# Part of the one-hot products moved from VectorE to GpSimd, and one of fifteen PSUM units from ScalarE to VectorE, in a graph network's matrix build

## The chip, the cores and the metric

One NeuronCore of one Trainium2 chip runs the whole program. The metric is the device time of one execution in microseconds, as the median over several executions. A core has TensorE (PE, matrix products into PSUM), VectorE (DVE), ScalarE (ACT), GpSimd (POOL) and SyncE (SP, which here only issues DMAs). "PEld" in the rows is TensorE's weight load.

## The reference, cut to what matters

Four graph layers follow one another on 3125 nodes with 128 features and 103125 edges, each with a residual and a layer norm:

```python
agg = segment_sum(x[src], dst)                       # layers 0, 1 (twice, as a mean), 3
neigh = zeros.at[dst].add(norm[:, None] * h[src])    # layer 2, four times, with edge weights
```

The kernel does not gather rows per edge. It builds two dense node-by-node matrices once, the count matrix (how many edges run from one node to another, fp16) and the weight matrix (their summed weights, fp32), and every later aggregation is a product with one of them. The change touches only this build.

## The kernel before, in words

**Start (to about 56 us).** Edge records are gathered by destination, split into codes of the source node (`hi_c`, `lo_c`, the two digits of its number) and into two fp16 pieces of the weight (`w_c`, a higher and a lower one), each edge in a slot. TensorE turns the records (`record_rows`) into PSUM banks given by `record_bank`, and ScalarE copies them out (`record_columns`, semaphore `col_ok`). TensorE also turns the node rows (`turn_x`) and ScalarE copies those out (`take_x`, semaphore `xt0_ok`).

**Build (about 56 to 250 us).** The 25 chunks of 125 nodes are taken in `PAIRS` = 13 pairs; of the first pair only the second half has nodes. A pair has 126 positions T, and each position is a small product on TensorE: the one-hot of the high digit (64 slots by 128, `hot_hi`) times three matrices of 26 columns side by side, `hot_lo[:, 0]` (the one-hot of the low digit, `eq`), `[:, 1]` (the same times the higher weight piece) and `[:, 2]` (times the lower piece). The first gives counts, the other two add up to weights.

- VectorE makes these in three steps of 42 positions (`produce(q, u)`): a compare with `iota_lo` gives `eq` (1092 fp16 elements a partition, L816), a compare with `iota_hi` gives `hot_hi` (5376, L818), and one product gives both weighted matrices (2184, L822). Each step waits until TensorE has used the buffers of the pair before it.
- TensorE sums positions in `UNITS` = 15 units (u0 to u6 have 8 positions, u7 has 7, u8 to u14 have 9; L1723, 4 matmuls a position) into a ring of three PSUM slots of two banks each, so unit u needs the slot of unit u-3 emptied. Between units, at u3, u5, u9, u11 and u13, it puts ten matmuls of layer 0's aggregation with the pair before ("lump", `sum_counts`, L1696) into bank 7.
- ScalarE empties each unit in two copies (`leave`: counts L1274, weights L1275), and after u13 copies bank 7 out (`sum_out`, L1280). Semaphores `counts_out` and `weights_out` free the slot.
- SP stores the staged halves of the matrices to HBM (L467 to L477) when `weights_out` has come far enough.

TensorE's loop runs u8 to u14 of pair q and then u0 to u7 of pair q+1. So in the rows the order is: u8, lump, u9, u10, lump, u11, u12, lump, u13, u14, u0, u1, u2, lump, u3, u4, lump, u5, u6, u7, and again u8.

**Layers (250 to 1073 us).** The matrices are read back from HBM and multiplied (L1594, L1601). Nothing here is touched.

GpSimd has, between the start and the end of the build, one memset (L598) of a staging half that TensorE's first lump reads (`blank_ok`).

Of the kernel before, what the change touches and what calls it, by code (L numbers as in the profile page):

```python
# [23 lines left out]
F16 = mybir.dt.float16  # L24
# [10 lines left out]
NP = 125  # L35
# [13 lines left out]
UNITS = 15  # L49
# [6 lines left out]
STEPS = len(STEP_AT) - 1  # L56
SUM_BANK = 7
# [45 lines left out]
def build_program(nc, x, edge_pairs, edge_w, dst_blocks, edge_feats, w, out):  # L103

    ctx = ExitStack()
    with ctx:
# [177 lines left out]
        def record_bank(b, n):  # L284

            return ps[:, b % 4, 0:n * TPC] if b < 12 else ps[:, 6, (b - 12) * TPC:(b - 12 + n) * TPC]

        def first_bank(q, general):

            return 6 + q if q < 2 and not general else 2 + q % 2  # L290

# [35 lines left out]
        rows_in = sem("rows_in")  # L327
        wm_ok = sem("wm_ok")
# [70 lines left out]

        def by_mode(eng, fast, general):  # L400
# [12 lines left out]
        def _(sp):  # L413
# [48 lines left out]
            def fast_loads():  # L462
# [3 lines left out]
                sp.wait_ge(weights_out, UNITS + OUT_PAD)  # L466
# [4 lines left out]
                with sp.Fori(0, PAIRS // 2) as h:  # L471
                    for i, odd in enumerate((1, 0)):
                        for j, n in enumerate((UNITS_OF[0], UNITS)):
                            sp.wait_ge(weights_out, 2 * UNITS * h + UNITS * (i + 1) + n + OUT_PAD)
# [55 lines left out]
        def _(pool):  # L530
# [64 lines left out]
            def fast():  # L595

                pool.wait_ge(rec_ok, RECS)
                nc.gpsimd.memset(stg_c[0][:, 0], 0.0).then_inc(blank_ok, 1)  # L598
                pool.wait_ge(sums_ok, UNITS * PAIRS + SUMS_PAD)
# [65 lines left out]
        def _(dve):  # L665
# [136 lines left out]
            def produce(q, u, first=0):  # L802
# [11 lines left out]
                if not first:  # L814
                    dve.wait_ge(sums_ok, UNITS * q + UNITS_TO[u] - UNITS + SUMS_PAD)
                v.tensor_tensor(eq.rearrange("p t (a j) -> p t a j", j=2), numbers(iota_lo, n, LO),  # L816
                                code(lo_c[:, bass.ds(q, 1), t0:t0 + n, :], LO), ALU.is_equal).then_inc(eq_ok, 1)
                v.tensor_tensor(hot_hi[u][:, e, :].rearrange("p t (a j) -> p t a j", j=2), numbers(iota_hi, n, 128),  # L818
                                code(hi_c[:, bass.ds(q, 1), t0:t0 + n, :], 128), ALU.is_equal)
                dve.wait_ge(eq_ok, STEPS * q + u + 1)  # L820
                both = w_c[:, bass.ds(q, 1), t0:t0 + n, :, :].rearrange("p q t k j -> p (q t k) j")
# [229 lines left out]
            def fast():  # L1051
                dve.wait_ge(iotas, 1)
                dve.wait_ge(col_ok, 4)
# [94 lines left out]
        def _(act):  # L1148
# [106 lines left out]
            def fast():  # L1255

                def sums_of(u, weight):

                    bank, n = 2 * (u % SLOTS3), UNIT_AT[u + 1] - UNIT_AT[u]
                    src = ps[:, bank:bank + 2, 0:2 * LO * n].rearrange("p b (t m) -> p m b t", m=2 * LO)  # L1260
                    return src[:, LO * weight:LO * weight + NC]

                def leave(q, odd, u):

                    j = int(u >= UNITS_OF[0])
                    a, z = UNIT_AT[u] - TPC * j, UNIT_AT[u + 1] - TPC * j
                    by = int(z == TPC)

                    def halves(stg):

                        return stg[odd][:, j, :, by:by + NP - 1].rearrange("p k (h t) -> p k h t", h=2)[:, :, :, a - by:z - by]

                    act.wait_ge(sums_ok, UNITS * q + u + 1 + SUMS_PAD)
                    s.activation(halves(stg_c), sums_of(u, 0), ACT.Copy).then_inc(counts_out, 1)  # L1274
                    s.activation(halves(stg_w), sums_of(u, 1), ACT.Copy).then_inc(weights_out, 1)  # L1275
# [7 lines left out]
                def pair(q, odd, first=False):  # L1283
# [5 lines left out]
                    for u in range(NO_UNITS if first else 0, UNITS):  # L1289
                        leave(q, odd, u)  # L1290
# [81 lines left out]
        def _(pe):  # L1372
# [307 lines left out]
            def fast():  # L1680
# [21 lines left out]
                def chunk(q, odd):  # L1702
                    counts = (stg_all[0:NP, bass.ds((q + 1) % 2, 1), 0:STG_C // 2].bitcast(F16)
                              .rearrange("p a (j k t) -> p (a j) k t", j=2, k=NC))
                    for u in range(UNITS_OF[0], UNITS) if odd else range(0, UNITS_OF[0]):
                        if u == LUMP_AT[0]:
                            pe.wait_ge(counts_out, UNITS * q)
# [3 lines left out]
                        if u == NO_UNITS + 1:  # L1711
                            pe.wait_ge(col_ok, 12)
# [143 lines left out]
```

## Time and profile before

| what | us |
|---|---|
| median of three runs | 1073.33 (1070.99 to 1074.55) |
| the profiled execution, its own time | 1075.03 |
| its span, first to last instruction | 1073.2 |
| around the span | 1.83 |
| build, from the first unit product (60.23) to its last (about 249) | about 189 |

An engine's busy time is the time its instructions took; consecutive instructions of an engine overlap a little, so a step's cost is best read from the start of one row to the start of the next. "[0.33 <-PE ps L1723]" behind a row says that the engine sat idle for 0.33 us before it and that the release came from that instruction. In a chain row, "ACT" or "PE" is the engine on which the chain ran at that time.

### The profile page before, as it was taken

The page shows a single profiled execution, that of the slowest core. Times are in us where ns is not written, and L with a number is a line of the kernel's source. Part 1 is how long each engine was busy: PE and PEld are TensorE (multiplying, and loading weights), DVE is VectorE, ACT ScalarE, POOL GpSimd, SP SyncE. Part 2 cuts the span into 40 slices and gives each one's busy share as a digit, 9 for nine tenths or more (in the row PEclk, how much of TensorE's full clock was granted, in tenths as well). Part 3 has the DMA queues.
Part 4 walks back from the last instruction along what each step waited for, and adds up shares of the span by engine and source line. Part 5 has one row for each costly group of instructions (what it writes and reads, how often), then busy time and mean ns, then how long its engine had stood idle before and what let it go on. Part 6 is the DMA issues. An engine that isn't in the chain of part 4 may idle for free.

```text
span 1073.2 us, 24684 instructions
## 1 busy us (share of the span) xinstructions
PE 1000.5 (93%) x10246; PEld 595.3 (55%) x10246; DVE 510.1 (48%) x1033; ACT 283.4 (26%) x575; POOL 100.1 (9%) x122
## 2 busy tenths in 40 slices
PE   0379999999999999999999999999999999999997
PEld 0367777777546556444465444564445644447454
DVE  7889999993322244211242332242233434345344
ACT  0879999996200011100000000000000001112100
POOL 4610000003321200000000000000000000000100
PEclk9989999999999999999999999999999999999999
DMA  8326887889898847887669786598765897745951
GB/s 259 78 93 279 346 328 320 336 328 358 262 379 340 316 184 286 335 329 264 232 244 419 283 313 246 194 406 335 304 236 209 354 384 268 310 152 206 418 214 34
DMA packets 55970, 299.99 MB, mean 280 GB/s; under 512 B 7456, under 2 KB 10546, under 8 KB 52339
## 3 DMA queue, kind: packets, MB, share of 16 engines
q1 hardware_dynamic: 52576, 289.65, 70.1%
q0 software_dynamic: 3344, 9.67, 2.8%
q8 instruction: 32, 0.52, 0.2%
q14 instruction: 18, 0.15, 0.0%
HBM read 236.45 MB, written 62.86 MB: 279 GB/s over the span
## 4 chain that ended last, share of the span: by engine, by line
PE 88%; issue 3%; ACT 3%; POOL 2%; DVE 2%; DMA 1%; ACTq 0%; SPq 0%; DVEq 0%; POOLq 0%
PE ps L1601 49%; PE ps L1594 19%; PE ps L1696 7%; PE ps L1723 6%; PE ps L1513 2%; PE ps L1557 2%; PE ps L1544 2%; POOL arena L563 2%; ACT arena L1275 1%; ACT arena L1274 1%; DMA edge_table<-arena 1%; PE ps L1452 0%; DMA arena<-in_edge_w 0%; DMA arena<-edge_table,ptr 0%; PE ps L1739 0%
## 5 line engine op out<-in xcount | busy, mean ns | idle before, releaser
L1601 PE MATMUL ps<-arena 125*128 125x500 f32 (+2 forms) x700 | 267.8, 537 | 0.0
L1601 PE MATMUL ps<-arena,parts_even 125*128 125x500 f32 (+2 forms) x700 | 267.5, 537 | 0.0
L1601 PEld LDWEIGHTS ps<-arena,parts_even 125*128 125x128 f32 x700 | 130.5, 188 | 125.8 <-issue 111.3
L1601 PEld LDWEIGHTS ps<-arena 125*128 125x128 f32 x700 | 130.3, 188 | 124.8 <-issue 110.4
L978 DVE TENSOR_TENSOR arena<-ps,arena 128x500 f32<-128x500 f32 (+2 forms) x28 | 17.4, 623 | 296.8 <-PE ps L1601 296.8
L1359 ACT ACTIVATE arena<-arena,bcol 128x500 f32<-128x500 f32 (+2 forms) x28 | 18.7, 667 | 482.4 <-DVE arena L981 482.4
L1594 PE MATMUL ps<-arena 125*128 125x500 f16 (+3 forms) x700 | 137.3, 352 | 1.0 <-POOL arena L627 0.8
L1274 ACT ACTIVATE arena<-ps 128x450 f16<-128x450 f32 (+1 forms) x187 | 116.7, 624 | 13.2 <-PE ps L1723 13.2
L1723 PE MATMUL ps<-arena 64*128 64x52 f16 (+1 forms) x6300 | 98.1, 177 | 17.9 <-ACT arena L1275 14.3
L818 DVE TENSOR_TENSOR arena<-arena 128x5376 f16<-128x5376 f16 (+1 forms) x38 | 110.8, 2917 | 0.0
L1275 ACT ACTIVATE arena<-ps 128x450 f32<-128x450 f32 (+1 forms) x187 | 110.2, 589 | 0.0
L1723 PEld LDWEIGHTS ps<-arena 64*128 64x128 f16 x6300 | 87.6, 93 | 35.6 <-ACT arena L1275 17.4
L1594 PEld LDWEIGHTS ps<-arena 125*128 125x128 f16 (+1 forms) x700 | 66.8, 96 | 66.6 <-issue 1.5
L603 POOL DMA_INDIRECT arena<-in_edge_feats,ptr x25 | 23.6, 945 | 664.2 <-DVE S L1032 472.8
L1696 PE MATMUL ps<-arena,parts_even 125*128 x630 | 80.1, 273 | 2.9 <-issue 2.9
L1594 PE MATMUL ps<-arena,parts_even 125*128 125x500 f16 (+3 forms) x350 | 69.3, 352 | 0.0
L1696 PEld LDWEIGHTS ps<-arena,parts_even 125*128 125x128 f16 x630 | 56.1, 97 | 11.3 <-issue 3.2
L901 DVE SCALAR_TENSOR_TENSOR arena<-ps,inv_n,brow 125x128 f32<-125x128 f32 x50 | 14.2, 345 | 78.6 <-PE ps L1513 78.6
L1594 PEld LDWEIGHTS ps<-arena,parts_even 125*128 125x128 f16 (+1 forms) x350 | 33.5, 96 | 31.7 <-issue 0.5
L822 DVE TENSOR_TENSOR arena<-arena 128x2184 f16<-128x2184 f16 (+1 forms) x38 | 48.5, 1276 | 0.0
L1351 ACT ACTIVATE arena<-ps 128x500 f32<-128x500 f32 (+2 forms) x21 | 11.4, 542 | 104.7 <-PE ps L1594 104.7
L1364 ACT ACTIVATE std<-mv,eps_col 125x4 f32<-125x4 f32 (+2 forms) x21 | 6.2, 297 | 119.8 <-DVE mv L834 119.8
(189 smaller groups left out, 724.7 us busy)
## 6 DMA issues: line engine op xcount, KB each, us to landing
arena<-weight_mats SPq DMA_DIRECT2D x20, 3250.0 KB, 11.7
arena<-weight_mats SPq DMA_DIRECT2D x20, 3000.0 KB, 10.1
arena<-count_mats SPq DMA_DIRECT2D x15, 3125.0 KB, 17.7
weight_mats<-arena SPq DMA_DIRECT2D x25, 1562.5 KB, 8.0
count_mats<-arena SPq DMA_DIRECT2D x25, 781.2 KB, 3.7
arena<-weight_mats SPq DMA_DIRECT2D x4, 2437.5 KB, 8.7
arena<-weight_mats SPq DMA_DIRECT2D x4, 2250.0 KB, 8.0
arena<-count_mats SPq DMA_DIRECT2D x3, 2343.8 KB, 14.0
```

What stands on the lines that cost most here:

```text
L563: nc.gpsimd.indirect_dma_start(sdw[:, c].rearrange("p s t -> p (s t)"), None, table_v, bass.IndirectOffsetOnAxis(ptr3[:, c:c + 1], 1)).the ...
L603: nc.gpsimd.indirect_dma_start(attrs[c % 3].rearrange("p s t -> p (s t)"), None, feats_v, bass.IndirectOffsetOnAxis(ptr8[:, c:c + 1], 1)). ...
L818: v.tensor_tensor(hot_hi[u][:, e, :].rearrange("p t (a j) -> p t a j", j=2), numbers(iota_hi, n, 128), code(hi_c[:, bass.ds(q, 1), t0:t0 + ...
L822: v.tensor_tensor(hot_lo[u][:, 1:3, e, :].rearrange("p k t m -> p t k m"), eq.unsqueeze(2).to_broadcast([128, n, 2, LO]), both.unsqueeze(2 ...
L1274: s.activation(halves(stg_c), sums_of(u, 0), ACT.Copy).then_inc(counts_out, 1)
L1275: s.activation(halves(stg_w), sums_of(u, 1), ACT.Copy).then_inc(weights_out, 1)
L1513: ins = t.matmul(o, a, b[:, :], start=(i == 0 and not (general and r == 7)), stop=(i == len(terms) - 1), skip_group_check=(general and r = ...
L1544: t.matmul(ps[:, 4 + q % 2, 0:z - a], WT["L2_W"][:, :], XT[:, a:z], start=True, stop=True).then_inc(s2_done, 1)
L1594: ins = t.matmul(o, lhs, rhs, start=(not loop and k == 0 and j == 0), stop=(not loop and k == NC - 1 and j == 1))
L1601: ins = t.matmul(o, xs[:, k, :], rhs, start=(k == 0), stop=(k == NC - 1))
L1696: ins = t.matmul(o, parts_even[:, j, k, :], counts[:, :, k, :], start=(k == 0 and j == 0), stop=(k == NC - 1 and j == 1), skip_group_check ...
L1723: ins = t.matmul(ps[:, bank + j, o + (LO if a else 0):o + 2 * LO], hot_hi[step][rows, e, :], hot_lo[step][rows, a:z, e, :], start=(T == UN ...
```

## The change

- Of the three products of a step, VectorE now makes one (`hot_lo[:, 1]`), and GpSimd the lower weight product `hot_lo[:, 2]` (`second_weights`), released by the same `eq_ok` that VectorE's own product waits for; TensorE waits for it with a semaphore of its own (`lowest_ok`).
- VectorE's two compares take the row of numbers from PSUM (bank 6) in place of SBUF; two copies at the head of the build put them there, after `xt0_ok` says that the turned rows have left that bank. For this the last four records move from bank 6 to bank 7, and TensorE's wait for `col_ok` moves ahead of the lump at u9 and asks for all sixteen.
- Unit u10 of every pair is emptied by VectorE (`take_unit`), between step 0 and step 1 of the next pair, with its own semaphore (`unit_out`), for which TensorE waits ahead of u13. ScalarE's counts drop from 15 to 14 a pair in every wait.
- On GpSimd the memset of the staging half comes after the first, half-long lower product.

```diff
+        hi_numbers = ps[:, 6, 384:448].bitcast(F16)
+        lo_numbers = ps[:, 6, 448:448 + LO // 2].bitcast(F16)
...
-                sp.wait_ge(weights_out, UNITS + OUT_PAD)
+                sp.wait_ge(weights_out, ACT_UNITS + OUT_PAD)
...
+                def second_weights(q, u, first=0):
+                    t0, n = max(first, STEP_AT[u]), STEP_AT[u + 1] - max(first, STEP_AT[u])
+                    e = slice(t0 - STEP_AT[u], t0 - STEP_AT[u] + n)
+                    pool.wait_ge(eq_ok, STEPS * q + u + 1)
+                    nc.gpsimd.tensor_tensor(hot_lo[u][:, 2, e, :], hot_lo[u][:, 0, e, :],
+                                            w_c[:, q, t0:t0 + n, 1, 0].unsqueeze(2).to_broadcast([128, n, LO]),
+                                            ALU.mult).then_inc(lowest_ok, 1)
+                pool.sem_inc(lowest_ok, 1)
+                second_weights(0, 1, TPC)
                 pool.wait_ge(rec_ok, RECS)
                 nc.gpsimd.memset(stg_c[0][:, 0], 0.0).then_inc(blank_ok, 1)
+                second_weights(0, 2)
+                pool.wait_ge(col_ok, 16)
+                for q in range(1, PAIRS):
+                    for u in range(STEPS):
+                        second_weights(q, u)
...
-                v.tensor_tensor(eq.rearrange("p t (a j) -> p t a j", j=2), numbers(iota_lo, n, LO),
+                v.tensor_tensor(eq.rearrange("p t (a j) -> p t a j", j=2), numbers(lo_numbers, n, LO),
...
-                v.tensor_tensor(hot_hi[u][:, e, :].rearrange("p t (a j) -> p t a j", j=2), numbers(iota_hi, n, 128),
+                v.tensor_tensor(hot_hi[u][:, e, :].rearrange("p t (a j) -> p t a j", j=2), numbers(hi_numbers, n, 128),
...
-                v.tensor_tensor(hot_lo[u][:, 1:3, e, :].rearrange("p k t m -> p t k m"),
-                                eq.unsqueeze(2).to_broadcast([128, n, 2, LO]),
-                                both.unsqueeze(2).to_broadcast([128, 2 * n, LO // 2, 2]), ALU.mult).then_inc(hots_ok, 1)
+                v.tensor_tensor(hot_lo[u][:, 1, e, :].rearrange("p t (a j) -> p t a j", j=2),
+                                eq.rearrange("p t (a j) -> p t a j", j=2),
+                                code(w_c[:, bass.ds(q, 1), t0:t0 + n, 0, :], LO), ALU.mult).then_inc(hots_ok, 1)
...
                 dve.wait_ge(iotas, 1)
+                dve.wait_ge(xt0_ok, GROUPS)
+                v.tensor_copy(ps[:, 6, 384:448], at(116200, 128, [64]))
+                link(v.tensor_copy(ps[:, 6, 448:448 + LO // 2], at(116456, 128, [LO // 2])))
...
-                with dve.Fori(1, PAIRS) as q:
-                    for u in range(STEPS):
-                        produce(q, u)
+                def take_unit(q, odd):
+                    dve.wait_ge(sums_ok, UNITS * q + DVE_UNIT + 1 + SUMS_PAD)
+                    dve.wait_ge(mats_out[odd], 32 * q + (-16 if odd else MATS_PAD))
+                    dve.wait_ge(agg0_done, q + 1)
+                    v.tensor_copy(halves(stg_c[odd], DVE_UNIT), sums_of(DVE_UNIT, 0)).then_inc(unit_out, 1)
+                    v.tensor_copy(halves(stg_w[odd], DVE_UNIT), sums_of(DVE_UNIT, 1)).then_inc(unit_out, 1)
+                with dve.Fori(0, PAIRS // 2) as h:
+                    for odd in range(2):
+                        produce(2 * h + odd + 1, 0)
+                        take_unit(2 * h + odd, odd)
+                        produce(2 * h + odd + 1, 1)
+                        produce(2 * h + odd + 1, 2)
+                take_unit(PAIRS - 1, 0)
...
                     for u in range(NO_UNITS if first else 0, UNITS):
-                        leave(q, odd, u)
+                        if u != DVE_UNIT:
+                            leave(q, odd, u)
...
+                        if u == NO_UNITS + 1:
+                            pe.wait_ge(col_ok, 16)
                         if u in LUMP_AT:
...
-                        if u == NO_UNITS + 1:
-                            pe.wait_ge(col_ok, 12)
-                        pe.wait_ge(weights_out, UNITS * q + u - SLOTS3 + 1 + OUT_PAD)
+                        pe.wait_ge(weights_out, ACT_UNITS * q + units_of_act(u - SLOTS3 + 1) + OUT_PAD)
+                        if u - SLOTS3 == DVE_UNIT:
+                            pe.wait_ge(unit_out, 2 * q + 2)
...
                                 pe.wait_ge(hots_ok, STEPS * q + step + 1)
+                                pe.wait_ge(lowest_ok, STEPS * q + step + 1)
```

## Rows read from the trace of the kernel before

**Rows 1.** The page, busy time, share of the span and instructions of each engine.

```profile
PE 1000.5 (93%) x10246; PEld 595.3 (55%) x10246; DVE 510.1 (48%) x1033; ACT 283.4 (26%) x575; POOL 100.1 (9%) x122
```

**Rows 2.** Busy time by engine in a stretch inside the build (DMA share, GB/s last).

```profile
100.00:150.00 50.00, 45.51 (x1920) 38.72 (x1918) 49.02 (x33) 47.94 (x107) 0.00 (x0) 1.00 0.80 328
```

**Rows 3.** Chain of waits, 100 to 180 us: shares by line, then start, us, what.

```profile
by line: PE ps L1696 40.6%; PE ps L1723 35.0%; issue 9.7%; ACT arena L1275 7.2%; ACT arena L1274 5.3%; ACTq L1273 0.8%; ACT x_buf L1280 0.6%; ACTq L1280 0.4%; ACTq L1297 0.3%; ACTq L1287 0.1%; ACTq L1288 0.1%
...
140.36 0.62 PE ps L1723 x36
140.97 1.18 PE ps L1696 x10
142.16 1.00 PE ps L1723 x72
...
146.52 0.57 PE ps L1723 x36
...
149.43 0.56 PE ps L1723 x32
...
151.18 0.90 PE ps L1723 x64
...
153.26 0.52 PE ps L1723 x32
...
154.91 0.62 PE ps L1723 x36
```

**Rows 4.** ACT in order of time: start, us, what, idle before it.

```profile
55.10 1.74 ACT L1189 ACTIVATE XT<-ps 128x500 f32<-128x500 f32 x3 [0.25 <-PE ps L1389]
...
143.68 0.62 ACT L1274 ACTIVATE arena<-ps 128x450 f16<-128x450 f32 x1
...
144.93 0.61 ACT L1274 ACTIVATE arena<-ps 128x450 f16<-128x450 f32 x1 [0.19 <-PE ps L1723]
...
147.11 0.62 ACT L1274 ACTIVATE arena<-ps 128x450 f16<-128x450 f32 x1 [0.19 <-PE ps L1723]
...
153.80 0.58 ACT L1274 ACTIVATE arena<-ps 128x400 f16<-128x400 f32 x1 [0.17 <-PE ps L1723]
```

**Rows 5.** DVE in order of time, one step of the build.

```profile
139.37 0.73 DVE L816 TENSOR_TENSOR arena<-arena 128x1092 f16<-128x1092 f16 x1 [0.33 <-PE ps L1723]
140.01 2.95 DVE L818 TENSOR_TENSOR arena<-arena 128x5376 f16<-128x5376 f16 x1
142.88 1.29 DVE L822 TENSOR_TENSOR arena<-arena 128x2184 f16<-128x2184 f16 x1
144.09 0.72 DVE L816 TENSOR_TENSOR arena<-arena 128x1092 f16<-128x1092 f16 x1
```

**Rows 6.** POOL in order of time: the memset, and two-input operations after the build.

```profile
56.17 2.70 POOL L598 MEMSET arena<- 128x3125 f16 x1 [7.62 <-DVE mode L798]
...
259.61 1.16 POOL L635 TENSOR_TENSOR arena<-x_buf,arena 125x512 f16<-125x512 f32 x1
...
271.62 1.06 POOL L627 TENSOR_TENSOR arena<-arena 125x500 f16<-125x500 f16 x1
...
281.92 0.67 POOL L635 TENSOR_TENSOR arena<-x_buf,arena 125x256 f16<-125x256 f32 x1
```

**Rows 7.** DVE in order of time: two operations with one input in PSUM.

```profile
268.81 0.69 DVE L1008 TENSOR_TENSOR arena<-ps,brow 125x512 f32<-125x512 f32 x1 [0.74 <-PE ps L1513]
...
271.94 0.56 DVE L1008 TENSOR_TENSOR arena<-ps,brow 125x384 f32<-125x384 f32 x1 [0.26 <-PE ps L1513]
```

**Rows 8.** Chain of waits, 50 to 100 us (the head of the build).

```profile
57.04 0.44 DVE arena L816
...
64.36 0.46 PE ps L1723 x24
...
68.19 0.57 PE ps L1723 x36
...
75.70 2.89 issue
```

More of the change, by code:

```diff
@@ L56 @@
 STEPS = len(STEP_AT) - 1
+DVE_UNIT = 10
+ACT_UNITS = UNITS - 1
 SUM_BANK = 7
@@ L284, in record_bank @@
         def record_bank(b, n):
-            return ps[:, b % 4, 0:n * TPC] if b < 12 else ps[:, 6, (b - 12) * TPC:(b - 12 + n) * TPC]
+            return ps[:, b % 4, 0:n * TPC] if b < 12 else ps[:, SUM_BANK, (b - 12) * TPC:(b - 12 + n) * TPC]
         def first_bank(q, general):
             return 6 + q if q < 2 and not general else 2 + q % 2
+        hi_numbers = ps[:, 6, 384:448].bitcast(F16)
+        lo_numbers = ps[:, 6, 448:448 + LO // 2].bitcast(F16)
         consts = sem("consts")
@@ L327, in build_program @@
         rows_in = sem("rows_in")
+        lowest_ok = sem("lowest_ok")
+        unit_out = sem("unit_out")
         wm_ok = sem("wm_ok")
@@ L398, in build_program, with units_of_act, sums_of, halves @@
         NO_UNITS = UNITS_OF[0]
+        def units_of_act(u):
+            return u - (u > DVE_UNIT)
+        def sums_of(u, weight):
+            bank, n = 2 * (u % SLOTS3), UNIT_AT[u + 1] - UNIT_AT[u]
+            src = ps[:, bank:bank + 2, 0:2 * LO * n].rearrange("p b (t m) -> p m b t", m=2 * LO)
+            return src[:, LO * weight:LO * weight + NC]
+        def halves(stg, u):
+            j = int(u >= UNITS_OF[0])
+            a, z = UNIT_AT[u] - TPC * j, UNIT_AT[u + 1] - TPC * j
+            by = int(z == TPC)
+            return stg[:, j, :, by:by + NP - 1].rearrange("p k (h t) -> p k h t", h=2)[:, :, :, a - by:z - by]
         def by_mode(eng, fast, general):
@@ L473, in fast_loads @@
                         for j, n in enumerate((UNITS_OF[0], UNITS)):
-                            sp.wait_ge(weights_out, 2 * UNITS * h + UNITS * (i + 1) + n + OUT_PAD)
+                            sp.wait_ge(weights_out, 2 * ACT_UNITS * h + ACT_UNITS * (i + 1) + units_of_act(n) + OUT_PAD)
                             sp.dma_start(two_counts[bass.ds(h, 1), i, j].rearrange("a p n -> p (a n)"),
@@ L1255, in fast @@
             def fast():
[L1257 to L1261, printed above, removed]
                 def leave(q, odd, u):
[L1265 to L1271, printed above, removed]
                     act.wait_ge(sums_ok, UNITS * q + u + 1 + SUMS_PAD)
-                    s.activation(halves(stg_c), sums_of(u, 0), ACT.Copy).then_inc(counts_out, 1)
-                    s.activation(halves(stg_w), sums_of(u, 1), ACT.Copy).then_inc(weights_out, 1)
+                    s.activation(halves(stg_c[odd], u), sums_of(u, 0), ACT.Copy).then_inc(counts_out, 1)
+                    s.activation(halves(stg_w[odd], u), sums_of(u, 1), ACT.Copy).then_inc(weights_out, 1)
                 def sum_out(q):
@@ L1706, in chunk @@
                         if u == LUMP_AT[0]:
-                            pe.wait_ge(counts_out, UNITS * q)
+                            pe.wait_ge(counts_out, ACT_UNITS * q)
+                        if u == NO_UNITS + 1:
+                            pe.wait_ge(col_ok, 16)
                         if u in LUMP_AT:
@@ L1747, in fast @@
                 product1(1)
-                pe.wait_ge(counts_out, UNITS * PAIRS)
-                pe.wait_ge(weights_out, UNITS * PAIRS + OUT_PAD)
+                pe.wait_ge(counts_out, ACT_UNITS * PAIRS)
+                pe.wait_ge(weights_out, ACT_UNITS * PAIRS + OUT_PAD)
                 for g in range(1, GROUPS):
```

1 line of the change is left out of this document (removed).

## The prediction, made before the run

> **What bounds the kernel now.** I read the page first: over the whole span TensorE is busy 93% and the others under half [rows 1], but that mean is made of stages. The change touches only the build, so the second view is busy time in a stretch of it: of 50 us VectorE works 49.02, ScalarE 47.94 and TensorE 45.51 [rows 2]. Read as shares, this says that VectorE and then ScalarE are full, and that taking work off both must pay. That reading is what has to be tested, since an engine can be nearly full and still end its work before it is needed.
>
> The third view tests it: the chain of waits over 100 to 180 us. It holds TensorE's two lines, ScalarE's copies and issue time, and no VectorE row [rows 3]. One turn of it, from the start of u8 to the next start of u8, is (starts subtracted, [rows 3]; lumps between rows at 1.18):
>
> u8 0.61, lump 1.19, u9 and u10 1.00, lump 1.18, u11 and u12 1.00, lump 1.18, u13 0.57; then ScalarE's u13, bank 7 and u14 until u2 may start, 147.09 to 149.43, 2.34; u2 0.57, lump 1.18, u3 and u4 0.90, lump 1.18, u5 0.52; then ScalarE's u5 until u8 may start, 153.78 to 154.91, 1.13. The sum is 14.55 us a pair, and 154.91 less 140.36 is 14.55.
>
> ScalarE stands in this turn with three units only, u13, u14 and u5. u10 is not in it: after u10's copies ScalarE waits 0.19 us for TensorE's u11, then 0.19 for u13, and 0.17 for u5 [rows 4]. It is caught up each time before the unit that counts. VectorE, too, begins its step 0 after 0.33 us of waiting for TensorE's u5 [rows 5]. It has slack, though little.
>
> **What the change costs and gives, in a settled pair.**
>
> *VectorE.* A step is 0.64 for the first compare (139.37 to 140.01), 2.87 for the second and 1.21 for the double product (142.88 to 144.09), 4.72 in all [rows 5]. The halved product writes 1092 elements: between 0.61 (half of 1.21) and 0.64 (the compare of the same size); I take 0.64. Three steps fall from 14.16 to 12.45. In return come two copies of 450 fp32 elements out of PSUM: VectorE's two PSUM rows give 0.69 us for 512 and 0.56 for 384 elements [rows 7], so about 0.63 for 450, 1.26 for both. Sum: 13.7 against a turn of 14.55. VectorE's idle time grows from about 0.4 to 0.85 us a pair; the end of the turn does not move.
>
> *The compares from PSUM.* No row of before has a 16-bit operand in PSUM. At best they cost what they cost now, 2.87 and 0.64; at worst they lose the packing of two 16-bit elements. The fp32 rows from PSUM rise by 0.13 us for 128 elements, 1.0 ns each [rows 7], the fp16 compare takes 2.87 us for 5376, 0.53 ns each [rows 5]; so at worst 5.7 and 1.2. I take the present price, because the form and the element width are those of the rows of before and only the place of one operand differs; both ends enter the range.
>
> *GpSimd.* It gets three products of 1092 elements a pair, each released when `eq` is ready. Its two-input rows: 1.16 us for 512 and 0.67 for 256 elements, so 1.9 ns an element, and 1.06 for 500 in fp16 [rows 6]. For 1092 that is 2.25 us. It starts with VectorE's second compare, which lasts 2.87; so it ends some 0.5 us before VectorE's own product, and neither is late for TensorE. The cover is that compare: if GpSimd took over 2.7 us and the two products couldn't run together, each step would grow, and with some 0.85 us of slack a pair the turn would grow from about 3.0 us a product on.
>
> The Trainium skill (SBUF — State Buffer, Who interferes with whom) has it that a VectorE instruction with two SBUF inputs and a GpSimd instruction that reads SBUF hold each other off for a whole instruction, while one with a single SBUF input does not. The trace agrees with the second half: VectorE's PSUM-and-SBUF operation at 271.94 took its 0.56 us inside a GpSimd product that took 1.06 [rows 6, 7]. By the first half VectorE's remaining product would wait for a late GpSimd, which is a rival below.
>
> *ScalarE.* It loses two copies a pair, 0.45 us each on average (47.94 us for 107, [rows 2]), so 0.9 us, just before a wait for u11. The wait grows by the same amount. Gain in the turn: nothing.
>
> *New waits.* TensorE's u13 now waits for VectorE's copies of u10. u10 has ended at about 143.2 (142.16 and 1.00, [rows 3]); VectorE's step 0 starts at 139.37 and lasts 4.15, the copies end near 144.8, and u13 starts at 146.52: 1.7 us to spare. Queued behind `take_unit` on VectorE are steps 1 and 2; they end at about 149 and 153.1, earlier than now. The waits for `lowest_ok` are passed by the time that TensorE comes to them; a passed one costs nothing that shows: u9 and u10, with a wait for a step in their middle, took the same 1.00 as 72 matmuls should at u3 and u4's rate (0.90 for 64, [rows 3]). SP's waits count ScalarE's units only, and its last ones lie behind u13 or u7, so the stores start as before.
>
> **The head of the build, once.** VectorE now waits for the turned rows: ScalarE's last copies of them end at 56.84 [rows 4], the first step started at 57.04 [rows 8]. Two small copies into PSUM are not in the trace; at least nothing, at most two of the 0.56 [rows 7]; I take 0.4. So the first half step runs 57.45 to 59.55 (half of 4.15), the second would end at 63.7. GpSimd makes the first product (1.15 us from about 57.85) to 59.0, then the memset of 2.70 [rows 6] to 61.7, then the second product to 63.95. TensorE's u10, which waited for step 2 until 64.36 [rows 8], starts between 64.05 and 64.65 (the later if VectorE's product had to wait for GpSimd's). But then VectorE makes step 0 of the next pair (4.15) before it empties u10 (1.26): u13, which started at 68.19 [rows 8] once the lumps were through, now starts at 69.3 to 70.1. That is 1.1 to 1.9 us late, I take 1.5. Behind it the chain is TensorE and ScalarE again, so the delay is passed on whole. One thing might change it: TensorE stood still 2.89 us at 75.70 without a visible release [rows 8]; the same stop, 1.5 later, is my assumption.
>
> The tail costs nothing: u10 of the last pair is emptied while TensorE sums u11 and u12.
>
> **Sum.** 12 settled pairs at 0, the head +1.5. The span goes from 1073.2 to 1074.7 and the profiled execution from 1075.03 to about 1076.5; that execution lies 1.7 above the median of the runs shown, so for the median 1073.33 + 1.5 = 1074.8. Its own range is 1071 to 1078: the head between -2 (a shorter stop at 75.70) and +4 (a longer one). Under 0.3%, 3.2 us, a measurement of this kernel can't tell from no change.
>
> **Rivals.**
>
> 1. *The compares lose their packing* (12 in 100). Per step 1.2, 5.7 and 0.64, so 22.6 for three and 23.9 with the copies: VectorE becomes the bound, 9.3 us a pair over 14.55, 112 us over 12 pairs, about 1185. For it: no 16-bit PSUM operand is in the trace to show otherwise. Against it: the width of the data is unchanged. [...]
> 2. *GpSimd and VectorE hold each other up* (9 in 100). It decides from a product of 3.0 us. At 3.5 us a step is 0.64 + 0.1 + 3.5 + 0.64 = 4.9, with the copies 15.9 a pair: +1.4, 16 us, 1091. If GpSimd can't start until the compare is through, a step is 0.64 + 2.87 + 2.25 + 0.64 = 6.4, 20.5 a pair: +5.9, 71 us, 1146. Against it: 2.25 us by its rows, and the pair at 271.94.
> 3. *ScalarE is the bound, as the shares say* (8 in 100, faster). 13 units of 0.9 are 12 us: 1061. For it: 47.94 of 50 busy. Against it: the waits behind u10 [rows 4] and a chain without u10 [rows 3].
> 4. *The change makes the head worse than worked out* (6 in 100): u13 of the first pair, the memset behind GpSimd's first product and a longer code stop, together above +4: 1078 to 1083.
>
> **How the numbers follow.** The forecast, an unmoved turn and a head of -2 to +4, has 65 in 100; within it some 8 are slower by over 3.2 us and 3 faster by it, counting the scatter of runs (1070.99 to 1074.55). Slower: 12 + 9 + 6 + 8 = 35 less 1 for the mildest form of rival 2, 34. Faster: 8 + 3 = 11. Same: 55. The range runs from 1066, which leaves out most of rival 3, to 1091, which leaves out rival 1 and the harder form of rival 2: together about 2 in 10.
>
> **What would show it.** Right: a turn still near 14.55 us in the chain, u10's copies on VectorE of about 0.6 us each, ScalarE's wait ahead of u11 near 1.1 us, the second compare still near 2.9 us, GpSimd products of 2.0 to 2.5 us that end before VectorE's product starts, VectorE waiting about 0.8 us a pair for u5, and u13 of the first pair starting 1 to 2 us later than 68.19. Wrong: a compare of over 5 us (rival 1); VectorE idle ahead of, or stretched in, its product (rival 2); a turn near 13.6 us (rival 3).

## The result, and the profile after

The changed kernel takes 1077.98 us (median of 7 executions, 1076.15 to 1079.53) against 1073.33 for the kernel before (7 executions on the same chip, 1069.69 to 1074.55). The ratio is 1.0047, 95% interval 1.0031 to 1.0062: slower, by 4.65 us in the medians. The forecast was 1074.8 with a range of 1066 to 1091. The profiled execution has a span of 1076.0 and a time of its own of 1077.98; that is 2.95 over the profiled execution of before.

The page's busy times, and busy time in the stretch from 100 to 150 us (answers to [rows 1, 2]):

```profile
PE 1004.8 (93%) x10246; PEld 598.5 (56%) x10246; DVE 503.2 (47%) x1061; ACT 271.4 (25%) x549; POOL 176.2 (16%) x160
```

```profile
100.00:150.00 50.00, 46.12 (x1931) 39.38 (x1930) 46.81 (x40) 43.75 (x98) 20.37 (x11) 1.00 0.81 333
```

VectorE went from 49.02 to 46.81 busy and ScalarE from 47.94 to 43.75. Both were unloaded as planned, and the time did not fall. The chain of waits, 100 to 180 us (answers to [rows 3]; start, us, what):

```profile
by line: PE ps L1739 40.0%; PE ps L1769 35.5%; issue 9.4%; ACT arena L1317 6.6%; ACT arena L1316 5.4%; ACT x_buf L1322 1.5%; ACTq L1315 0.8%; ACTq L1322 0.4%; ACTq L1340 0.3%; ACTq L1329 0.1%; ACTq L1330 0.1%
...
142.27 0.62 PE ps L1769 x27
...
148.43 0.57 PE ps L1769 x36
...
151.34 0.56 PE ps L1769 x32
...
155.16 0.52 PE ps L1769 x32
...
156.92 0.62 PE ps L1769 x27
```

It is the same chain with the same members, TensorE and ScalarE's u13, u14 and u5. But u8 to u8 is 156.92 - 142.27 = 14.65, not 14.55. From u8 to u13 it is 6.16 (before 6.16), from u13 to u2 2.91 (2.91), from u2 to u5 3.82 (3.83), and from u5 to u8 1.76 (1.65): all of the 0.1 us stands ahead of u8. TensorE in order of time shows the stop there, and the source view of line 1764, the wait for `lowest_ok`, shows what is new in it:

```profile
142.27 0.62 PE L1769 MATMUL ps<-arena 64*128 64x52 f16 x36 [0.50 <-ACT arena L1317]
```

```profile
L1764 PEldq EVENT_SEMAPHORE  x50: 51/51/51, 61.6 to 247.1; - x50
```

The same row of the kernel before:

```profile
140.36 0.62 PE L1723 MATMUL ps<-arena 64*128 64x52 f16 x36 [0.40 <-ACT arena L1275]
```

Ahead of u8 TensorE comes to three waits: `weights_out` for u5, `hots_ok`, and now `lowest_ok`, which stands as an instruction of its own of 51 ns. The last two are long satisfied, but they lie behind the first, which has just been released.

VectorE and GpSimd in one settled pair (answers to [rows 5, 6]), and ScalarE's waits (answers to [rows 4]):

```profile
141.19 0.73 DVE L856 TENSOR_TENSOR arena<-ps,arena 128x1092 f16<-128x1092 f16 x1 [1.10 <-PE ps L1769]
141.83 2.95 DVE L858 TENSOR_TENSOR arena<-ps,arena 128x5376 f16<-128x5376 f16 x1
144.70 0.72 DVE L861 TENSOR_TENSOR arena<-arena 128x1092 f16<-128x1092 f16 x1
145.41 0.63 DVE L1108 CAST arena<-ps 128x450 f16<-128x450 f32 x1
145.96 0.62 DVE L1109 COPY arena<-ps 128x450 f32<-128x450 f32 x1
146.49 0.72 DVE L856 TENSOR_TENSOR arena<-ps,arena 128x1092 f16<-128x1092 f16 x1
```

```profile
141.99 2.03 POOL L626 TENSOR_TENSOR arena<-arena 128x1092 f16<-128x1092 f16 x1 [3.30 <-DVE arena L856]
```

```profile
54.43 1.74 ACT L1245 ACTIVATE XT<-ps 128x500 f32<-128x500 f32 x3 [0.24 <-PE ps L1432]
...
146.84 0.61 ACT L1316 ACTIVATE arena<-ps 128x450 f16<-128x450 f32 x1 [1.13 <-PE ps L1769]
...
149.03 0.61 ACT L1316 ACTIVATE arena<-ps 128x450 f16<-128x450 f32 x1 [0.21 <-PE ps L1769]
...
155.71 0.58 ACT L1316 ACTIVATE arena<-ps 128x400 f16<-128x400 f32 x1 [0.18 <-PE ps L1769]
```

The compares with one operand in PSUM keep their price (0.64 and 2.87 from start to start). GpSimd's 2.03 us lie inside the second compare. ScalarE's gain went into its wait ahead of u11, 1.13 in place of 0.19. The waits that count (0.21, 0.18) are what they were.

The head, as the chain from 50 to 100 us has it (answers to [rows 8]):

```profile
56.86 0.46 DVE arena L856
57.39 1.11 POOL arena L626
58.50 2.65 POOL arena L633
...
61.70 0.81 PE ps L1769 x35
62.51 2.20 PE ps L1739 x10
...
69.10 0.57 PE ps L1769 x36
...
76.49 3.40 issue
```

**Where the 2.95 us of the profiled executions come from.** The turned rows were all out 0.67 us earlier in this execution (54.43 and 1.74 make 56.17; before, 55.10 and 1.74 make 56.84, [rows 4]). From there to u13 of the first pair it is 12.93 against 11.35: +1.58. From u13 to u8 (82.50, before 80.80) 13.40 against 12.61: +0.79, of which 0.51 is the longer stop (3.40 against 2.89) and 0.1 the third wait. The next turn is 0.09 shorter. The ten turns after it (98.30 to 244.87, before 96.69 to 242.22) take 146.57 against 145.53: +1.04. The sum, 2.65, is what the first product with the finished matrices shows: it starts at 252.99 against 250.33. The rest of the 2.95 lies outside the build.

That leaves 1.7 us between 2.95 and the 4.65 of the medians. Executions of both kernels lie in two groups, some 4 to 6 us apart. Of 86 executions of the kernel before that stand beside the experiments (one of 2092 us left out), 33 lie under 1072.6 and 53 from 1072.9 to 1076.1; of the 19 of the changed kernel (with e7 below) three lie under 1074 and 16 between 1075.3 and 1079.7. The groups are told apart by time alone, and their edges are not sharp: 1072.51 and 1072.90 are neighbours, and 1076.15 of the changed kernel has the granted clock of the lower executions (0.995). Each profiled execution of the upper group (before, after, and e1 and e9 below) has the stop at 76 to 82 us; no profiled execution of a lower group has it.

### The profile page after: what moved, and what is told of

It reads as the page before. It is cut to its first block, busy times and chain, and to the rows that moved or that the text cites. A ratio compares the mean times of both kernels' runs of the same rounds, so it can differ in the third digit from the quotient of the medians.

```text
span 1076.0 us, 24790 instructions
## 1 busy us (share of the span) xinstructions
PE 1004.8 (93%) x10246; PEld 598.5 (56%) x10246; DVE 503.2 (47%) x1061; ACT 271.4 (25%) x549; POOL 176.2 (16%) x160
## 4 chain that ended last, share of the span: by engine, by line
PE 89%; issue 3%; ACT 3%; POOL 2%; DMA 1%; DVE 1%; ACTq 0%; SPq 0%; DVEq 0%; POOLq 0%
PE ps L1644 49%; PE ps L1637 19%; PE ps L1739 7%; PE ps L1769 6%; PE ps L1556 2%; PE ps L1600 2%; PE ps L1587 2%; POOL arena L587 2%; ACT arena L1317 1%; ACT arena L1316 1%; DMA edge_table<-arena 1%; PE ps L1495 0%; DMA arena<-in_edge_w 0%; DMA arena<-edge_table,ptr 0%; PE ps L1785 0%
## 5 line engine op out<-in xcount | busy, mean ns | idle before, releaser
L1316 ACT ACTIVATE arena<-ps 128x400 f16<-128x400 f32 (+2 forms) x174 | 108.0, 621 | 28.4 <-PE ps L1769 27.4
L858 DVE TENSOR_TENSOR arena<-ps,arena 128x5376 f16<-128x5376 f16 (+1 forms) x38 | 110.7, 2913 | 0.0
L1317 ACT ACTIVATE arena<-ps 128x400 f32<-128x400 f32 (+2 forms) x174 | 101.7, 584 | 0.0
L626 POOL TENSOR_TENSOR arena<-arena 128x1092 f16<-128x1092 f16 (+1 forms) x38 | 76.3, 2008 | 114.0 <-DVE arena L856 114.0
L1447 PE MATMUL ps<-ident,arena 125*128 125x63 f16 x200 | 10.2, 231 | 30.8 <-DVEq L788 30.6
```

The source lines that it names most:

```text
L626: nc.gpsimd.tensor_tensor(hot_lo[u][:, 2, e, :], hot_lo[u][:, 0, e, :], w_c[:, q, t0:t0 + n, 1, 0].unsqueeze(2).to_broadcast([128, n, LO]) ...
L1316: s.activation(halves(stg_c[odd], u), sums_of(u, 0), ACT.Copy).then_inc(counts_out, 1)
L1317: s.activation(halves(stg_w[odd], u), sums_of(u, 1), ACT.Copy).then_inc(weights_out, 1)
```

## Experiments

Two theories at the start. *First:* taking u10 off ScalarE and a product off VectorE is worth nothing, and three small things cost: the third wait at u8, the later head, and the stop at 76 us. *Rival:* the new work on VectorE or GpSimd holds somebody up in every turn.

**The third wait (e1_hoist).** The changed kernel, where TensorE does not wait for `lowest_ok` at u8's first position; that product was already waited for where step 1 begins, in u5, three units earlier, and for the first pair once ahead of the loop.

```diff
+                pe.wait_ge(lowest_ok, 2)
...
-                                pe.wait_ge(lowest_ok, STEPS * q + step + 1)
+                                if T != TPC:
+                                    pe.wait_ge(lowest_ok, STEPS * q + step + 1)
```

> The changed kernel, with TensorE's wait for GpSimd's product ahead of u8 taken once ahead of the loop (inside the loop it was passed already, at position 42). Theory A: that wait is an instruction of its own between ScalarE's release of the slot and u8, and it is what lengthened the turn from 14.55 to 14.65 us; so the turn goes back to 14.55, u8's stop from 0.50 to 0.40, and the time falls by 11 or 12 times 0.10, about 1.2 us, from 1078.0 to 1076.8. Rival B: the turn grew because VectorE and GpSimd slow ScalarE's copies or TensorE through the memories; then the turn stays at 14.65 and the time at 1078.0.

1076.68 (12 executions), ratio 1.0013 (0.9996 to 1.0029); three executions near 1071, one of 1074.1, eight near 1077. TensorE in order of time:

```profile
142.72 0.62 PE L1770 MATMUL ps<-arena 64*128 64x52 f16 x36 [0.39 <-ACT arena L1317]
...
157.26 0.62 PE L1770 MATMUL ps<-arena 64*128 64x52 f16 x36 [0.39 <-ACT arena L1317]
```

The stop ahead of u8 is back at 0.39 and the turn at 157.26 - 142.72 = 14.54. Eleven turns of 0.105 are 1.15 us. Group for group it is 1.0 and 1.2 us under the changed kernel of e7 below (medians 1077.24 against 1078.27, 1071.14 against 1072.28), though on another chip. e2 and e3 below ran on one chip and differ in this wait alone: 1.5 us in either group (1073.01 and 1071.50, 1077.59 and 1076.06). That settles the turn: one wait instruction.

**The memset (e2_memset_first, e3_hoist_memset).** GpSimd clears the staging half ahead of its first product; e3 has this and e1's edit.

```diff
-                second_weights(0, 1, TPC)
                 pool.wait_ge(rec_ok, RECS)
                 nc.gpsimd.memset(stg_c[0][:, 0], 0.0).then_inc(blank_ok, 1)
+                second_weights(0, 1, TPC)
```

> The changed kernel, with GpSimd's memset put back ahead of its first product. Theory A: TensorE's first unit starts about 60.0 instead of 61.7 us and at full clock, but then waits for VectorE's second step (until about 64) and u13 of the first pair for VectorE's copies of u10 (until about 69.3, where it started at 69.1 in the changed kernel): gain between 0 and 0.5 us, 1077.5 to 1078. Rival B: the late first unit and the half clock behind it are all that the head lost, and 1.5 to 2 us come back: 1076 to 1076.5.

> Both edits before this one together. If the loss of the change is the turn's 0.10 us and the head, this is the sum of the two: 1076.3 to 1076.8 with theory A of both, 1075 with theory A of the first and rival B of the second. If both edits work and the time still stays 2 us or more above 1073.3, the rest lies in u13's wait for VectorE in the first pair.

e2: 1073.17 (12), ratio 1.0012 (0.9996 to 1.0029). e3: 1071.61 (12), ratio 0.9990 (0.9975 to 1.0005). In both, nine executions lie low and three high. TensorE of e2 in order of time:

```profile
59.72 0.61 PE L1769 MATMUL ps<-arena 64*128 64x52 f16 x36 [1.75 <-DVE arena L861]
...
69.06 2.33 PE L1769 MATMUL ps<-arena 64*128 64x52 f16 x136 [1.38 <-DVE arena L1109]
```

TensorE starts 1.98 us earlier than in the changed kernel, and u13 comes at the same time as there, 69.06: here it waits for VectorE's copies of u10 (L1109). In the changed kernel's own profile u13 waits for nothing. Its chain there goes through the memset, the first unit at 61.70 and a lump of 2.20 us, which is 1.18 at full clock (granted clock 0.50 from 62.0 to 64.7 us); VectorE's copies were through at 68.92, u13 began at 69.04. So two paths, equally long, end at u13, and taking away the memset alone gains nothing there. What the earlier start changes is the stop, which is gone in both profiles.

**The stop at 76 us (e5_before_late_store, e6_after_late_store, e7_after_again).** In the profiles with the stop, the first two stores begin their packets at 71.6 (before) and 72.5 (after). Here the first stores wait for seven units more, in either kernel (e6 has the same edit on `ACT_UNITS`); e7 is the changed kernel unaltered, beside them.

```diff
-                sp.wait_ge(weights_out, UNITS + OUT_PAD)
+                sp.wait_ge(weights_out, UNITS + 7 + OUT_PAD)
```

> The kernel before, with SyncE's first two stores to HBM issued only when seven units of the next pair are emptied too (about 79 instead of 70.8 us). Its runs so far lie in two groups, near 1071 and near 1074.7, and the profiled one, of the upper group, has TensorE standing 2.9 us at 75.7 and then at half clock. Theory A: that stop comes about when these stores fill the queues while TensorE goes through its loop for the first time; with the stores later the stop is gone and all runs lie in the lower group, near 1071. Rival B: the stop has nothing to do with the stores; then both groups stay and the median is near 1074.

> The changed kernel with the same edit. Theory A: its runs (1076.2 to 1079.5, all with the stop as far as profiled) move to 1072.5 to 1074, so that what is left against the kernel before with the same edit is the turn's 12 times 0.10 and the head without the stop, 2 to 3 us in all. Rival B: no move, 1077 to 1078.

> The changed kernel itself once more, on the chip of these runs. If the stop is what splits the runs, and the change only makes it likelier, then some of twelve runs should lie a good 4 us under the others, near 1073, and most near 1077.5; if the change lost its time elsewhere, all lie in one group near 1078.

e5: 1071.30 (12; 1070.78 to 1072.32), ratio 0.9985 (0.9972 to 0.9998). e6: 1074.50 (12; 1072.85 to 1075.82), ratio 1.0015 (1.0002 to 1.0027). e7: 1077.87 (12; 1072.22 to 1079.65), ratio 1.0038 (1.0023 to 1.0053). With later stores each kernel has one group (that of e6 is 3.0 us wide) and its profile no stop: 2.2 us off the median of the kernel before, 3.4 off the changed one. With later stores the change costs 1074.50 - 1071.30 = 3.2 us. That is not its price without the stop, because the later stores are not free: e5 lies 0.8 us over the lower eleven executions of the kernel before beside it (median 1070.51), and e6 2.2 over the lower three of e7 (1072.28). Those lower groups are 1.8 us apart.

The rows of the profiles without the stop divide the price. From the end of the turned rows to the first product with the finished matrices it is 189.45 us in e5 (55.37 to 244.82), 190.47 in e3 (55.91 to 246.38) and 191.72 in e7 (55.81 to 247.53). So by the end of the build the head costs 1.0 us in e3. e7 lies another 1.25 above it; the two differ in the third wait (eleven turns of 0.105 are 1.15) and in the memset's place. Together that is 2.3 us.

What the stop is can be read in the DMA view. The queue named "instruction" moves single packets of 0.02 MB. The third one of the build, as the view of a half microsecond has it (packets, MB, share): for the changed kernel with the stop (77.0 to 77.5), and for the profiled execution of e7, one of the few without it (72.0 to 72.5):

```profile
q8 instruction: 1, 0.02, 11.1%
```

```profile
q8 instruction: 1, 0.02, 21.4%
```

| profiled execution | packets of this queue, in the half us from | first store's packets from | stop ends |
|---|---|---|---|
| before | 63.5, 68.5, 76.0 | 71.6 | 78.60 |
| after | 66.0, 69.5, 77.0 | 72.5 | 79.90 |
| e1 | 65.5, 69.5, 78.0 | 72.5 | 80.90 |
| e9 (below) | 67.0, 71.0, 79.0 | 74.4 | 81.82 |
| e7 | 64.5, 68.0, 72.0 | 72.1 | no stop |
| e2 | 64.5, 68.0, 72.0 | 72.5 | no stop |
| e3 | 63.5, 67.5, 71.5 | 72.3 | no stop |
| e5 | 62.0, 67.0, 72.0 | 77.9 | no stop |
| e6 | 65.0, 69.5, 73.5 | 80.2 | no stop |

Between packets lie 3.5 to 5 us. Where the third comes ahead of the first store, there is no stop; in e7 it was ahead by 0.1 us. Where it falls due behind, it comes 7.5 to 8.5 us after the second, when the first stores are near their end, and TensorE moves again some 3 us later. The other five profiles (e4, e8, e10, e11, e12) have the third packet ahead of the first store and no stop. The changed kernel and e7, the same program with the same late start (61.70 and 61.44), differ in TensorE's clock: 0.50 against 1.00 granted from 62.0 to 64.7 us, and the second packet comes at 69.5 against 68.0. Why the clock differed was not tried. That the packet carries TensorE's code is not written in the rows; all fourteen profiles fit it. The Trainium skill (Runtime: NRT & Kernel Launch, Instruction fetch mechanics) has each engine's instruction memory filled in blocks of 16 KiB over a DMA queue; the packets of 0.02 MB agree.

Behind the stop TensorE runs at half its clock for a while (granted clock 0.50 from 80 to 84 us in the changed kernel). Busy time from 76 to 84 us (engines as above, then the granted clock, DMA share, GB/s), after and e7:

```profile
76.00:84.00 8.00, 4.31 (x139) 3.30 (x138) 3.86 (x4) 4.24 (x11) 1.86 (x1) 0.65 0.30 121
```

```profile
76.00:84.00 8.00, 7.48 (x304) 6.42 (x303) 7.49 (x9) 6.72 (x16) 2.59 (x2) 1.00 0.71 290
```

From u13 to the second u8 after it, it is 29.20 us in the changed kernel (69.10 to 98.30) and 24.27 in e7 (68.62 to 92.89). So the stop costs 4.9 us, 3.40 of it standing still.

**Who empties u10 (e9_act_all).** ScalarE keeps all fifteen units; GpSimd's products and the three waits stay.

```diff
-DVE_UNIT = 10
-ACT_UNITS = UNITS - 1
+DVE_UNIT = 99
+ACT_UNITS = UNITS
...
-                        take_unit(2 * h + odd, odd)
```

> The changed kernel with ScalarE emptying all 15 units again; GpSimd's products, the compares from PSUM and the three waits stay. My theory (u10 is in no chain, so who empties it is worth nothing): the turn from u8 to u8 stays at 14.65 us, as in the changed kernel (14.655), ScalarE's wait ahead of u11 falls back from 1.13 to about 0.2 us, VectorE waits some 1.2 us more a pair, and the time is that of the changed kernel within 2 us, or 1 us lower since u13 of the first pair can't be held by VectorE. Rival (the copies on VectorE are what makes the turn longer, by delaying its products): the turn falls to 14.55. Other rival (ScalarE was the bound and the move does gain): the turn grows by 0.9 to 15.5, 11 us more.

1078.87 (6; 1077.95 to 1079.81), ratio 1.0069 (1.0051 to 1.0087) to a kernel before that was mostly in its lower group there. The chain has u8 at 143.25 and 157.89, a turn of 14.64, and ScalarE waits as in the kernel before:

```profile
147.82 0.61 ACT L1314 ACTIVATE arena<-ps 128x450 f16<-128x450 f32 x1 [0.20 <-PE ps L1767]
```

So the move of u10 is worth nothing in the turn in either direction.

The chain of e9 also tells what holds the head, since VectorE's copies can't hold u13 here:

```profile
59.28 2.65 POOL arena L633
...
63.30 2.20 PE ps L1737 x10
...
71.02 0.57 PE ps L1767 x36
```

The turned rows were out at 56.96, so u13 comes 14.06 us behind them, later than in the changed kernel (12.93). The memset and TensorE's half clock behind it are enough to make the head late.

**Without GpSimd's products (e11_no_pool).** VectorE makes both lower products in one operation of 2184, as before, and still empties u10.

```diff
-                second_weights(0, 1, TPC)
...
-                v.tensor_tensor(hot_lo[u][:, 1, e, :].rearrange("p t (a j) -> p t a j", j=2),
+                v.tensor_tensor(hot_lo[u][:, 1:3, e, :].rearrange("p k t m -> p t k m"),
...
-                                pe.wait_ge(lowest_ok, STEPS * q + step + 1)
```

> The changed kernel without GpSimd's products: VectorE makes both lower and half products in one operation of 2184 elements as before, and still empties u10; no wait for GpSimd's product is left. Theory: VectorE is now the bound, three steps at 4.72 (14.16) and two copies at 0.54 (1.08) make 15.25 us a pair and some 15.3 to 15.6 with its waits, 0.7 to 1.0 over 14.55, so 8 to 12 us over 12 pairs: near 1081 to 1086. That would show what GpSimd's part is worth: it pays for the copies and no more. Rival (VectorE's copies fill a wait that is there anyway): the turn stays 14.55 and the time is that of the kernel before.

1078.01 (4), ratio 1.0059 (1.0036 to 1.0082). VectorE is never idle from 100 to 150 us. VectorE in order of time, step 0 of one pair and of the next, and the chain's u8:

```profile
140.16 0.74 DVE L849 TENSOR_TENSOR arena<-ps,arena 128x1092 f16<-128x1092 f16 x1
...
155.34 0.74 DVE L849 TENSOR_TENSOR arena<-ps,arena 128x1092 f16<-128x1092 f16 x1
```

```profile
184.90 0.62 PE ps L1762 x36
...
200.08 0.62 PE ps L1762 x36
```

A settled turn is 15.18, as reckoned (15.25); the early ones differ (14.54 to 16.47), and eleven turns (79.61 to 245.62, less 11 x 14.55) cost 6.0 us, not the 8 to 12 expected: the theory was right in kind, and its price too high. GpSimd's part just pays for VectorE's copies.

**The numbers' place (e10_sbuf_numbers).** Both compares read their numbers from SBUF.

```diff
-numbers(lo_numbers, n, LO)
+numbers(iota_lo, n, LO)
...
-numbers(hi_numbers, n, 128)
+numbers(iota_hi, n, 128)
```

> The changed kernel with both compares reading their numbers from SBUF, as the kernel before did; GpSimd still makes the lower products. Theory (a VectorE instruction with two inputs in SBUF and a GpSimd instruction can't run together, as the product of 1.18 instead of 0.72 us beside GpSimd's 2.02 shows): GpSimd's product and the second compare, 2.03 and 2.87 us, follow each other, a step becomes 0.64 + 2.87 + 2.03 + 0.64 = 6.2 us, three and the copies 19.6, so the turn is 18.5 to 20 us and the time some 50 to 60 us longer, near 1130. Rival (they share the port element by element, each slowed): the two rows stretch, 3.5 to 5 us each, and the turn is 15 to 18. Other rival (no hold, the one case was something else): the turn stays 14.65 and the time within 2 us.

1125.36 (2), ratio 1.0502 (1.0472 to 1.0532). VectorE and GpSimd in order of time:

```profile
149.01 0.71 DVE L856 TENSOR_TENSOR arena<-arena 128x1092 f16<-128x1092 f16 x1
149.64 2.95 DVE L858 TENSOR_TENSOR arena<-arena 128x5376 f16<-128x5376 f16 x1
152.51 2.55 DVE L861 TENSOR_TENSOR arena<-arena 128x1092 f16<-128x1092 f16 x1
154.99 0.71 DVE L856 TENSOR_TENSOR arena<-arena 128x1092 f16<-128x1092 f16 x1
```

```profile
149.80 4.68 POOL L626 TENSOR_TENSOR arena<-arena 128x1092 f16<-128x1092 f16 x1 [2.37 <-DVE arena L856]
```

GpSimd's row begins beside the compare and ends 1.97 us after it (154.48 against 152.51): so its 2.03 us of work seem to begin only then. VectorE's product, 0.72 alone, is 2.55 long and ends 0.58 after GpSimd's row (155.06), which fits a wait for GpSimd. A step is 5.98 and three with the copies 19.0 (6.2 and 19.6 expected). So the numbers in PSUM are what lets GpSimd work beside VectorE.

**A unit that is in the chain (e4_u14, e8_best).** e3, where VectorE empties u14 in place of u10, between steps 1 and 2, and both waits ahead of u8 are taken earlier; stores and counts follow. e8 adds the later first stores and does the first two pairs ahead of VectorE's loop.

```diff
-DVE_UNIT = 10
+DVE_UNIT = 14
...
                         produce(2 * h + odd + 1, 0)
-                        take_unit(2 * h + odd, odd)
                         produce(2 * h + odd + 1, 1)
+                        take_unit(2 * h + odd, odd)
```

> As the run before, but VectorE empties u14 in place of u10 (between its steps 1 and 2), and the wait for the compares ahead of u8 is taken ahead of the loop too. Theory A (the turn holds ScalarE's u13, bank 7 and u14 one behind the other, and not u10): u2 may start when VectorE has emptied u14, while ScalarE empties u13; the part from u13's end to u2 falls from 2.34 to about 1.85 us, the turn from 14.55 to about 14.05, and 12 turns give 6 us: 1069 to 1071. Rival B (ScalarE's share of busy time is what counts, so any unit will do): no faster than with u10, 1075 to 1077. Rival C: VectorE's steps come too late with the copies between steps 1 and 2, and TensorE waits for them: slower than with u10.

> The version with u14 emptied by VectorE, with the late first store, and with the first two pairs taken out of VectorE's loop so that u14 of the first pair is emptied right after step 0. Theory: turn 14.0 as before it, no stop, u2 of the second pair no longer waits for VectorE; 1071.6 less 3 to 4 us, 1067.5 to 1069. If the time goes on being bound behind the build by the last stores and the first load (20 us in the chain of the version with u14), less of it shows: 1069.5 to 1071.

e4: 1071.61 (12; 1069.93 to 1072.80), ratio 0.9983 (0.9969 to 0.9997). e8: 1072.28 (12), ratio 0.9995 (0.9983 to 1.0007): no gain on e4. The chain of e4, u2 and then stores:

```profile
131.83 0.56 PE ps L1772 x32
...
145.82 0.57 PE ps L1772 x32
```

```profile
162.68 11.20 DMA weight_mats<-arena
...
221.08 11.12 DMA weight_mats<-arena
...
247.32 20.42 DMA arena<-count_mats
```

The turn falls to 13.99, 0.56 under 14.55: this unit was in the chain. (Some 0.08 of it is the stop ahead of u8, 0.31 in place of 0.39, where the second wait is gone too.) But from 160 us on the chain goes through the stores, from one to the next in 14.60 us ((221.08 - 162.68) / 4), and at the end the first read of the finished matrix sets the pace. e8 shows the same from its third pair on:

```profile
134.21 11.24 DMA weight_mats<-arena
...
221.82 10.82 DMA weight_mats<-arena
```

That is 87.61 over six, 14.60 again. So the staged stores are a second bound, level with TensorE's turn of 14.55, and a faster turn catches up with them.

**All three repairs (e12_hoist_memset_late).** e3 with the later first stores of e6.

> The changed kernel with the three repairs together: no third wait at u8, the memset ahead of GpSimd's first product, and the first two stores 7 units of ScalarE later. Theory (the three causes add up and nothing else is left): turn 14.55, no stop of some 3 us near 76 us, u13 of the first pair still held some 1 us by VectorE's copies; the time is that of the kernel before with late stores, 1071.3, within 1 us, all executions in one group. Rival (the repairs overlap: the later stores take away what the earlier memset gave): 1072.5 to 1074. Rival (it is faster than the kernel before with late stores, as the units moved pay once the repairs are in): under 1069.5.

1073.14 (12; 1071.85 to 1075.18), ratio 1.0013 (1.0001 to 1.0026). The theory missed by 1.8 us. The profile has the turn of 14.55 and no stop. But u13 waits 0.69 us for VectorE's copies of u10 (L1109), and the second u8 comes at 93.07, against 91.19 in e5. Of these 1.88 us, 0.64 is that the turned rows were out later (56.01 against 55.37); 1.24 is the head's price, which none of the three repairs touches and which my sum left out. It also came out 1.5 us over e3, whose stores are not held back, but on another chip; the build of the two profiles differs by 0.23 (190.70 against 190.47, counted as above). Two stores stand in its chain (8.18 us at 79.45, 13.94 at 102.75). What the rest is was not tried.

## Why the prediction was right or wrong

The time lies at the upper end of the forecast's own range (1071 to 1078), but what the prediction held likeliest, no change that can be told (55 in 100, within 3.2 us), did not come. It is slower by 4.65, and two of its steps failed: the wait that costs nothing, and the stop that stays as it was.

- **"The end of the turn does not move."** In mechanism right: the chain kept its members and left out u10 and the product, and e9, where u10 is back and only the products are moved, has the same turn, so that neither move gains; e11 shows that GpSimd's part only pays for VectorE's copies. In size wrong by 0.105 us a turn, 1.15 in all. The step that failed is "a passed one costs nothing that shows". Its evidence, u9 and u10 with a satisfied wait in their middle, had no wait ahead of it that was just released; at u8 the satisfied waits stand behind such a one, and their own 51 ns and more are added to its stop.
- **Compares from PSUM** at the present price: right (0.64, 2.87). The Trainium skill (VectorE: DVE Perf Modes, The perf-mode tier table) rates a two-tensor operation with any PSUM operand at one element a cycle. The 0.53 ns an element measured here, against 1.0 of the fp32 rows of [rows 7], decides against that. It agrees with the Trainium skill (Vector Engine (DVE) Microarchitecture Reference, Performance modes), which has two 16-bit values packed in each port read where all operands are two bytes wide with a step of one.
- **Half product** 0.63, inside 0.61 to 0.64. **u10's copies** 0.54 each, not 0.63; VectorE waits 1.0 to 1.1 us a pair, not 0.85.
- **GpSimd's product** 2.03 us, inside the band though under 2.25, and ahead of VectorE's product in every settled step. Rival 2 needed a late GpSimd; the head has one such step (GpSimd at 61.10, VectorE's product beside it):

```profile
62.53 1.18 DVE L861 TENSOR_TENSOR arena<-arena 128x1092 f16<-128x1092 f16 x1
```

```profile
61.10 2.02 POOL L626 TENSOR_TENSOR arena<-arena 128x1092 f16<-128x1092 f16 x1
```

  The product took 1.18 in place of 0.72 and ended 0.59 after GpSimd did, at 63.12, so its work seems to have begun only then. With e10 this shows the hold from both sides. The first half of the rule that the prediction cites from the Trainium skill (SBUF — State Buffer, Who interferes with whom) agrees with it.
- **ScalarE** absorbs its gain ahead of u11: right, 1.13 against 1.1. Rival 3 is refuted.
- **The head, +1.5:** right in size, 1.58 in the rows at u13 (in the profiles without the stop 1.0 is left of it at the end of the build, so it was not passed on whole), and half right in mechanism. VectorE's copies of u10 do hold u13, as e2 and e12 show. What was not worked out is that TensorE's first unit waits for the memset and starts at 61.70, before at 60.23, and in this execution then goes at half clock. In the changed kernel's profile and in e9 this path sets u13; that it came out as long as the predicted one is luck. In that profile the third packet falls behind the stores with it.
- **"The same stop, 1.5 later":** wrong. It is 0.5 us longer in the profile, and, judged by the times, it comes in some 16 of 19 executions, in the kernel before in some 53 of 86. The reduction to the median failed with it: I took the changed kernel's profiled execution to lie 1.7 us above its median, as that of before does, and it is the median. Both together are 2.2 us.

So of 4.65 us, about 1.6 was foreseen; 1.15 is the mis-sized wait and about 2.2 the stop. The earlier start of this one execution (-0.67) and 0.3 outside the build make up the rest, to 0.1. Head and stop together, 3.8, come near to rival 4 (a head worse than +4, 6 in 100), which named the memset and the longer stop.

## What to carry to other kernels

An engine that is 98% busy can be unloaded for nothing: before moving work, ask whether the unit moved is in the chain (u14 was, u10 was not), and then what stands just behind the chain (here the stores, at 14.60 us a turn level with the chain's 14.55). Count each wait that stands behind one just released, and take it earlier where its producer is long done. Where executions of a kernel fall into groups, find what the groups differ in before setting one profiled execution against a median.

The best kernels found are e4 and the kernel before with later first stores (e5): 0.17% and 0.15% under the kernel before, with both of its groups, and 0.6% under the changed one.

## What the runs showed of the hardware that I had not expected

- A satisfied wait of its own, 51 ns in TensorE's queue, costs 0.105 us when it stands behind a wait that has just been released.
- GpSimd's product takes 2.03 us beside a compare with one SBUF input, and 4.68 us beside the same compare with two.
- A packet of 0.02 MB on the instruction queue that falls due behind stores of some 420 GB/s (73 to 76.5 us) comes some 4 us late, and TensorE stands still for about 3 us (2.89 to 3.40) and runs at 1.2 in place of 2.4 GHz behind that (granted clock 0.50).
